# Two-head attentions, cross-attention and feed-forward: order of the output copies, and unread matrix products in waits of TensorE

**Profile.** One profiled execution on the slowest core, in us unless ns is written; L12 is line 12 of the kernel. 1 busy time (PEld: TensorE's weight loads), 2 busy tenths in 40 slices (PEclk: granted clock), 3 DMA queues, 4 the chain that ended last, 5 costly groups with the idle time before them and its releaser, 6 DMA issues.

```text
span 830.3 us, 19413 instructions
## 1 busy us (share of the span) xinstructions
PE 738.7 (89%) x7664; PEld 541.5 (65%) x7666; DVE 546.9 (66%) x1242; ACT 382.2 (46%) x993; POOL 268.6 (32%) x318
## 2 busy tenths in 40 slices
PE   6899999799999997999679999989988869878997
PEld 3688888557777786857537666764454454636876
DVE  5578777634655544799657888868479842348677
ACT  1467766222433321276536777722356532322453
POOL 3656675362111600030125555421123103300351
PEclk9999999999999999999999999999979988979999
DMA  4411122021000210013001111600000000000011
GB/s 162 140 41 40 29 79 76 6 63 42 24 24 24 80 47 6 12 52 124 17 19 47 39 40 40 213 1 0 1 2 2 2 2 0 21 1 1 24 34 51
DMA packets 26049, 33.73 MB, mean 41 GB/s; under 512 B 3809, under 2 KB 17265, under 8 KB 25970
## 3 DMA queue, kind: packets, MB, share of 16 engines
q1 hardware_dynamic: 25970, 32.63, 12.7%
HBM read 31.55 MB, written 1.05 MB: 39 GB/s over the span
## 4 chain that ended last, share of the span: by engine, by line
PE 57%; DVE 21%; ACT 13%; issue 4%; DMA 2%; POOL 2%; SPq 0%; DVEq 0%; ACTq 0%; POOLq 0%
ACT L1p L893 7%; PE psum L1229 5%; PE psum L352 5%; PE psum L72 5%; PE psum L73 4%; PE psum L74 4%; PE psum L1200 3%; PE psum L823 3%; PE psum L1861 3%; PE psum L813 2%; PE psum L1759 2%; PE psum L836 2%; PE psum L1214 2%; PE psum L1255 2%; DVE L1nm L927 1%
## 5 line engine op out<-in xcount | busy, mean ns | idle before, releaser
L893 ACT ACTIVATE L0p<-psum,L0nm 128x256 f32<-128x256 f32 x128 | 59.0, 473 | 41.5 <-DVE L0nm L927 41.5
L893 ACT ACTIVATE L1p<-psum,L1nm 128x256 f32<-128x256 f32 x128 | 59.0, 473 | 32.9 <-DVE L1nm L927 32.9
L927 DVE TENSOR_REDUCE L1nm<-psum 128x1 f32<-128x256 f32 (+1 forms) x96 | 42.9, 502 | 6.7 <-PE psum L813 6.6
L1395 DVE TENSOR_REDUCE a_nm<-psum 128x8 f32<-128x512 f32 x16 | 11.0, 686 | 53.3 <-PE psum L1263 53.3
L927 DVE TENSOR_REDUCE L0nm<-psum 128x1 f32<-128x256 f32 (+1 forms) x96 | 42.9, 502 | 1.4 <-PE psum L813 1.4
L80 PE MATMUL psum<-ones_bf,identity_bf 128*128 128x512 bf16 x118 | 29.6, 405 | 7.5 <-POOL identity_bf L165 7.5
L2441 DVE SCALAR_TENSOR_TENSOR x_tok<-psum,m_prob,x_tok 128x256 f32<-128x256 f32 x64 | 26.9, 474 | 13.2 <-PE psum L74 13.2
L823 PE MATMUL psum<-identity,L1p 128*128 128x128 f32 x256 | 34.1, 277 | 0.0
L1229 PEld LDWEIGHTS psum<-ahead_ctx,a_xp 128*128 128x128 f32 x256 | 29.2, 192 | 6.3 <-issue 3.2
L823 PE MATMUL psum<-identity,L0p 128*128 128x128 f32 x256 | 33.2, 273 | 0.0
L1154 POOL TENSOR_TENSOR a_w_high<-ahead_ctx,ones 128x512 fp32r<-128x512 f32 x7 | 9.1, 1294 | 73.9 <-DMA ahead_ctx<-in_L_attn_pos 73.9
(11 more groups left out here) (334 smaller groups left out, 2273.6 us busy)
## 6 DMA issues: line engine op xcount, KB each, us to landing
L0ctx<-in_ctx SPq DMA_DIRECT2D x16, 256.0 KB, 2.7
ahead_ctx<-in_ctx SPq DMA_DIRECT2D x16, 256.0 KB, 2.6
L1ctx<-in_ctx SPq DMA_DIRECT2D x16, 256.0 KB, 2.6
ahead_ctx<-in_L_attn_w SPq DMA_DIRECT2D x8, 385.5 KB, 2.9
f_raw<-in_w_t SPq DMA_DIRECT2D x8, 256.0 KB, 3.4
x_tok<-in_x SPq DMA_DIRECT2D x2, 512.0 KB, 4.7
a_wo<-in_L_attn_out_kernel SPq DMA_DIRECT2D x1, 1024.0 KB, 7.1
m_up_raw<-in_L_ffn_W SPq DMA_DIRECT2D x8, 128.0 KB, 2.2
```

The costliest lines, as they stand in the source:

```text
L893: ins = act.activation(probs[slot][:, i, :], c.psum[:, i, 0:NKV], ACT.Exp, bias=neg_max[:, slot, i:i + 1], accum_out=row_sum[:, slot, i:i ...
L927: dve.tensor_reduce(neg_max[:, n % 2, low:high], c.psum[:, low:high, 0:NKV], AX.X, ALU.max, negate=True).then_inc(max_done, 1)
```

**Starting point.**

| what | value |
|---|---|
| time, median of 3 runs | 833.84 us (833.3 to 834.37) |
| the profiled execution's own time | 832.08 us |
| its span | 830.3 us |
| busy: TensorE, VectorE, ScalarE, GpSimd | 89%, 66%, 46%, 32% |
| chain that ended last: TensorE, VectorE, ScalarE | 57%, 21%, 13% |
| granted clock, 398 to 402 us (feed-forward's third group of tiles) | 0.57 |
| granted clock, 437 to 439 us (second step of the L1 cross-attention) | 0.50 |
| granted clock, 676 to 680, 680 to 684, 684 to 692 us (end of "ca", its projection) | 0.81, 0.50, 0.50 |
| granted clock, 692 to 697 and 697 to 705 us | 0.99, 1.00 |
| granted clock, 728 to 730, 730 to 736, 736 to 740 us (end of "mc", its projection) | 0.92, 0.50, 0.51 |
| 16 products of 128x512 f32 (L1200) at 698.09 us, clock 1.00 | 7.13 us |

**Reference program.**

```python
# L0 feed-forward (rows and weights quantized)
x1 = act_quant(layernorm(x)); h = gelu(x1 @ ternary(w1).T + b1)
x = x + act_quant(layernorm(h)) @ ternary(w2).T + b2
# L1 cross-attention, 16 heads of 16, padded keys masked
x = x + softmax(q @ k.T * scale + pad) @ v @ Wo + bo
# L1 self-attention
ctx = softmax(q @ k.T / 4 * sigmoid(gate)) @ v            # 16 heads of 16
ctx = ctx * (1.0 - 0.7) + _mha(xn, xn, ca_Win, ..., 4) * 0.7     # 4 heads of 64: "ca"
ctx = ctx * (1.0 - META_W) + _mha(ctx, ctx, mc_Win, ..., 4) * META_W   # 4 heads of 64: "mc"
x = x + ctx @ Wo + bo
```

**Modification.** In attentions without positions VectorE copies the outputs of group 0 only after the softmax of group 1 is finished, instead of ahead of the row sums of group 1. Unread products are added in four places: 13 after the first scores of the L1 cross-attention, 21 ahead of the last transposes of "ca" and of "mc", 7 ahead of the waits of each of the two feature projections, and 20 ahead of the first transposes of the feed-forward's hidden rows.

```diff
@@ cross_attention, tensor
         scores(0)
-        if not ahead:
+        if ahead:
+            keep_busy(c, pe, TURN_BANK, 13)
+        else:
             project_k(1)
@@ wide_attention
+    late_output = not positions
@@ wide_attention, tensor, body
                 if last and slot == 1:
                     if before_last_turn:
                         before_last_turn(pe)
+                    else:
+                        keep_busy(c, pe, UNIT_BANK, 21)
                     turn(g)
@@ wide_attention, vector, body
                     softmax_head(g + 1, 0)
                     softmax_head(g + 1, 1)
-                move_o(g, slot)
+
+                if late_output and last:
+                    outputs = [] if slot == 0 else [(g - 1, 0), (g, 1)]
+                else:
+                    outputs = [(g, slot)]
+                for o in outputs:
+                    move_o(*o)
@@ feature_projection
     def tensor(pe):
+        keep_busy(c, pe, 3, 7)
         for sem, value in ready:
             pe.wait_ge(sem, value)
@@ quantized_ffn, tensor
         pe.wait_ge(gelu_done, TT)
+        keep_busy(c, pe, 0, 20)
         for group in GROUPS:
             for t in group:
                 turn_hidden(t)
```

**Forecast.** TensorE was taken to stand on the path nearly throughout, at a low clock in the two small attentions; 5.2 + 4.2 + 0.6 + 0.4 = 10.4 us, 833.8 to 823.4 us, within 821.3 to 826.3.

**After the run.** New time over old: 0.9875, so faster.

The changed kernel takes 821.93 us (median of 4 runs, 821.23 to 823.91) against 833.57 us (832.52 to 834.37): 11.6 us less, a ratio of 0.9875 with a 95% interval of 0.9843 to 0.9907. The profiled execution is the slowest of the four, 823.91 us with a span of 822.1 us, against 832.08 and 830.3 us before. (The kernel before issues unread products at three places of its code, in nine executions, 118 products in all; the description ahead of the prediction says five.)

A forecast was written before the change was run, and what follows sets the result against it.

The forecast's parts named there:

- Sum: Whole kernel: 5.2 + 4.2 us in the small attentions, 0.6 cross-attention, 0.4 feed-forward; 10.4 us less, 823.4 us.
- Probabilities 1.4 us earlier: Small two-head attentions: with the first group's outputs no longer ahead of VectorE's row sums, the probabilities come 1.4 us earlier.
- Projection 2.6 us earlier, then 2.6 and 1.65 us shorter: Behind the small attentions: projections start 2.6 us earlier; their 9.74 and 8.76 us fall to 7.1 at full clock.
- The 21 products "delay the transposes by 0.1 at most": Small attentions: 21 products fill 4.6 us of the gap, end near the earlier probabilities, delay transposes 0.1 us at most.
- 0.2 us lost to the moved outputs: Small attentions: of the 0.5 us from transposes and 0.9 from values, 0.2 us is lost to the moved outputs.
- The feed-forward's 20 products stand where TensorE is dense: Feed-forward: work moves back 4.4 us into the 4.53 us gap; 1.7 saved, next rounding about 1.0 late, 0.4 net.
- The cross-attention: 13 products (2.9 us) fill the 2.86 us gap; scores and transposes lose their half clock, ScalarE's exponentials bound, 0.6 us remains.
- The way to slower, products at half clock: Added products run at half clock, 0.43 us each; sets of 21 end 4 us late, near 845 us; slower, chance 0.02.
- The seven products ahead of each projection: Ahead of the projections behind the small attentions: seven more products fill the 1.55 us there.

**Why the prediction was right in its sum, and where it was wrong.**

Main cause: TensorE's granted clock. In the two small two-head attentions TensorE idled 4.77 us for the last probabilities; the clock fell to 0.50 (1.2 GHz) and stayed there through the transposes, the last values and much of the projection of 16 products behind them. The unread products keep it at 1.00 (2.4 GHz): with them alone, VectorE's order unchanged, both projections took 7.13 instead of 9.74 and 8.76 us, and the 73 us from the first group's values of the first of these attentions to the output projection behind the second shrank by 6.8 us, from 72.95 to 66.15. VectorE's new order alone, without any product, shrank it by 3.7 us. Both together shrank it by 9.4 us, to 63.55 to 63.57 us in three different kernels, and with them but nothing else of the change the whole kernel was already at 822.95 us against 833.1.

Point by point:

- **Sum.** Forecast were 10.4 us less, 823.4 us; measured were 11.6 us less, 821.93 us. The trace finds 10.6 us in the touched places: 9.38 (forecast 9.4) in the small attentions, 0.67 (0.4) in the feed-forward, 0.59 (0.6) in the cross-attention; the rest of the two profiles differs by 2.4 us the other way, half clock in other stages that comes and goes between executions. The remaining 1 us between the medians and the 10.6 is smaller than the scatter between executions and belongs to no step. That the two small attentions came out at 9.4 to the tenth is in part luck: the forecast took the lengths 9.74 and 8.76 us of the projections from one execution, and in a profile of another kernel with these attentions unchanged they were 9.18 and 10.18 us, and the 73 us stretch took 73.80. Against that the saving is 10.2 us.
- **Probabilities 1.4 us earlier.** They came 6.07 instead of 7.38 us after the first group's values started: 1.31. The two copies that were moved are busy for 1.40 us, but the next instruction on VectorE started 1.31 us behind the start of the first of them (676.88 and 678.19 us), and that is what moving them gives back.
- **Projection 2.6 us earlier, then 2.6 and 1.65 us shorter.** It started 10.26 instead of 12.83 us after the same point, 2.57 us, in both attentions, and was 2.61 and 1.63 us shorter. The 2.57 are made of 1.31 from the order, 0.44 from the transposes and the copies behind them (forecast 0.5 less 0.2) and 0.82 from the values, which took 1.16 instead of 1.99 us (forecast 0.9). The terms miss by about 0.1 to either side and cancel.
- **The 21 products "delay the transposes by 0.1 at most".** Wrong. The forecast set their 4.6 us against the 4.77 us gap of the kernel before, but the new order cuts that gap to 3.45 us. The first head's probabilities were ready at 677.1 us, the products ran until 678.24: 1.1 us. It cost nothing, because the second head's probabilities came only at 678.7 and both heads' transposes fit around them. With 10 products the transposes of the first head started 1.0 us sooner against the same point, and the values behind both heads started 7.53 us after the first group's values, exactly as with 21.
- **0.2 us lost to the moved outputs.** Not seen. The copy of group 0's outputs ended at 680.03 us, ScalarE's copy of the transposed probabilities at 680.07, and the values started 0.11 us behind that.
- **The feed-forward's 20 products stand where TensorE is dense.** They did move its work back, by 4.3 us, into the later gap, which fell from 4.53 to 1.09 us. The third group's transposes started 0.84 us later (forecast 1.0) and took, with the keys behind them, 1.51 us less (1.7). The net is 0.67 us. The forecast wrote 0.4, but its own two terms, 1.7 saved and 1.0 late, give 0.7; it named nothing for the other 0.3, and with 0.7 its sum would have been 10.7 us. In other executions without the products the same place lost more clock, and the saving is up to 1.7 us.
- **The cross-attention.** 13 products took 2.93 us in a 2.86 us gap, the scores behind them were not late, the transposes took 1.09 instead of 1.97 us; 0.6 us was left, as the third scores then waited 0.89 us for ScalarE's exponentials, for which they had not waited before.
- **The way to slower, products at half clock.** It did not happen: the idle stretch comes behind dense work, and the products start right behind it. 21 of them took 4.55 us start to start, 0.217 us each. The Trainium skill ("TensorE: Matmul & The Clock Gate", section "Back-to-back issue gap") gives N / 2.4 + 2.5 ns at full clock for the isolated gap from one product to the next, by which 512 columns are an estimated 0.216 us; the trace agrees.
- **The seven products ahead of each projection.** They did not delay it: it started 1.57 us behind the end of the values with them (1.56 without). The granted clock was already 1.00 ahead of them and was 1.00 behind; whether it would have held without them no run shows.
- **What the prediction did not ask: how much of the gap has to be filled.** An idle gap of 3.45 us (order alone) lost the clock, and so did one of 2.86 us in the cross-attention. A gap of 3.5 us, filled with 10 products so that 1.19 us of idling was left, kept it, and the kernel took 822.33 us. Eleven of the 21 products are not needed. The 2.86 us gap lost the clock in all five profiles without its products. The Trainium skill ("TensorE: Matmul & The Clock Gate", section "Why this matters for your kernels") advises against idle gaps between bursts of products; the gaps of 2.86, 3.45, 4.53 and 4.77 us agree. Shorter ones are not safe by that: in the kernel after, the clock was 0.50 from 316 to 318 us behind gaps of 1.27 and 1.81 us, where before it stayed at 1.00 behind gaps of 1.52 and 1.66 us at the same place.

Against the one profile of the kernel before, the two effects overlap by 1.1 us (against the stretch of 73.80 us it would be 2.0). With the order alone the projections start 1.31 us earlier, twice, and that of "ca" fell from 9.74 to 8.60 us while that of "mc" rose from 8.76 to 8.85: 2.6 and 1.05, together 3.7 us. With the products alone they start 1.28 us earlier, twice, and save 4.24 us in length: 6.8. With both, the starts add (2.57, twice) but the 4.24 us include the 1.05: 9.4.

The whole-kernel times of the halves do not add that way: 5.0 us for the order and 4.1 us for the products. Two profiles of the kernel with the products alone show why differences of a few microseconds between medians are hard to assign here: the touched stretch took 66.15 us in both, yet the clock fell at 608 us in one and at 24 and 416 us in the other. Left open is whether the products or the order change how much clock is lost elsewhere on average.

The 20 products of the feed-forward and the 13 of the cross-attention, alone in the kernel, gave 833.39 us, a ratio of 0.9994 (0.9978 to 1.001). Their 1.3 us or more are in all three traces of kernels that have them; the median does not resolve them, though the interval allows 1.8 us.

**What to carry to other kernels.**

Where TensorE idles for a few microseconds ahead of dense work, price the work behind the gap at both clock levels before pricing the gap: here the two projections behind the gaps were worth 4.2 us, the reordering of VectorE's work 2.6. Filler work stood right behind the last real work here and ended ahead of the *last* input that the next work needs; that cost nothing. It need not fill the gap: 10 products did in a 3.5 us gap what 21 did. Placed in dense work it can still pay if it moves idle time out of a later gap. Judge changes of 1 us by the duration between the same instructions in two traces, beside medians that scatter by 2 us or more, and take more than one trace where the clock is low: with the clock held, the stretch took the same time within 0.02 us in three kernels, with the clock lost, 72.95 and 73.80 us in two with the same work.

**What the runs showed of the hardware.**

- The stretches of half clock do not sit still. Twenty-five executions of the kernel before ran from 829.53 us (mean granted clock 0.979) to 836.22 us (0.966), ten of the kernel with the small attentions' products alone from 823.46 us (0.994) to 831.01 us (0.981). In the same program a stretch at 24 to 32 us had a granted clock of 1.00 once and 0.57 the next time. The Trainium skill ("TensorE: Matmul & The Clock Gate", section "What's actually happening") says that the watch on TensorE's activity runs free of the program, so that the same kernel sees different numbers of slow products from run to run; these executions fit that.
- A lost clock is only partly lost time. Over the 25 executions of the kernel before, the time moves by 0.5 us for each microsecond of span times (1 - granted clock) (slope of a fitted line). That half-clock work often lies beside other engines' work is a likely reason, and not shown.
